# Two edits to TensorE's program: the first expert output ahead of the turned routing weights, and unread matmuls in the norm before the attention

**Trace summary.** One profiled execution on the slowest core, in us unless ns is written; L12 is line 12 of the kernel. 1 busy time (PEld: TensorE's weight loads), 2 busy tenths in 40 slices (PEclk: granted clock), 3 DMA queues, 4 the chain that ended last, 5 costly groups with the idle time before them and its releaser, 6 DMA issues. The chain is left out here.

```text
span 695.8 us, 6710 instructions; the slowest of 8 cores (682.5 to 695.8 us)
## 1 busy us (share of the span) xinstructions
PE 634.2 (91%) x1998; PEld 332.2 (48%) x1998; DVE 556.5 (80%) x607; ACT 445.2 (64%) x717; POOL 539.2 (77%) x235
## 2 busy tenths in 40 slices
PE   6859989998998998999899899749989999989998
PEld 3424334334333332433433333224567777668877
DVE  2079987997998899899999999998767787658345
ACT  1467855764884675686686597453448777539476
POOL 1079998898988999899999999996268899512066
PEclk8879998998998999999999999978999999989899
DMA  6072572324255140525323414510110000000000
GB/s 176 4 209 64 146 176 61 77 78 164 57 171 137 31 149 8 173 94 184 94 69 97 161 59 122 140 60 1 61 38 23 30 32 1 30 3 1 0 1 9
DMA packets 30408, 55.49 MB, mean 80 GB/s; under 512 B 4748, under 2 KB 6156, under 8 KB 30372
## 3 DMA queue, kind: packets, MB, share of 16 engines
q1 hardware_dynamic: 29508, 53.80, 26.7%
q10 hardware_dynamic: 864, 1.26, 0.8%
HBM read 54.39 MB, written 0.66 MB: 79 GB/s over the span
## 5 line engine op out<-in xcount | busy, mean ns | idle before, releaser
L1531 POOL TENSOR_TENSOR m_bx<-m_u,m_bb 128x1024 f32<-128x1024 f32 (+1 forms) x104 | 294.9, 2864 | 20.1 <-DVE m_u L1397 19.5
L1309 ACT ACTIVATE m_a_ps<-m_delta,m_aneg 128x512 f32<-128x512 f32 x256 | 170.8, 685 | 94.7 <-DVE m_h L1425 93.5
L1200 PE MATMUL m_y_ps<-m_pd,ident 128*128 128x512 f32 x352 | 182.3, 648 | 14.9 <-ACT m_y_ps L1321 13.2
L1425 DVE TENSOR_TENSOR_SCAN m_h<-m_a_ps,m_carry,m_bx 128x512 f32<-128x512 f32 x128 | 156.0, 1265 | 9.7 <-ACT m_a_ps L1309 7.9
L1425 DVE TENSOR_TENSOR_SCAN m_h<-m_a_ps,m_bx 128x512 f32<-128x512 f32 x128 | 148.3, 1206 | 16.2 <-ACT m_a_ps L1309 12.2
L543 POOL TENSOR_TENSOR f_gl<-f_g,f_gh 128x1024 fp32r<-128x1024 f32 (+1 forms) x48 | 103.6, 2172 | 32.5 <-ACT f_gh L521 32.1
L1200 PEld LDWEIGHTS m_y_ps<-m_pd,ident 128*128 128x128 f32 x352 | 64.8, 199 | 96.7 <-issue 66.4
L1436 DVE TENSOR_TENSOR m_pd<-m_h,m_c_ps 128x1024 f32<-128x1024 f32 x88 | 105.6, 1200 | 6.5 <-issue 2.6
L1541 POOL TENSOR_TENSOR m_pq<-m_h,m_cc 128x1024 f32<-128x1024 f32 x40 | 94.3, 2359 | 16.1 <-DVE m_h L1425 14.6
L1200 PE MATMUL m_y_ps<-m_pq,ident 128*128 128x512 f32 x160 | 76.4, 609 | 1.7 <-POOL m_pq L1541 1.7
L516 ACT ACTIVATE f_g<-f_h_ps,f_bias 128x512 f32<-128x512 f32 (+1 forms) x96 | 54.2, 610 | 36.2 <-PE f_h_ps L409 25.4
(11 more groups left out here) (217 smaller groups left out, 847.4 us busy)
## 6 DMA issues: line engine op xcount, KB each, us to landing
m_bb<-rows SPq DMA_DIRECT2D x128, 256.0 KB, 3.7
m_cc<-rows SPq DMA_DIRECT2D x40, 256.0 KB, 5.0
f_w<-in_ew SPq DMA_DIRECT2D x8, 512.0 KB, 3.4
m_cw<-in_cw SPq DMA_DIRECT2D x3, 512.0 KB, 4.7
m_wp<-in_wp SPq DMA_DIRECT2D x3, 386.5 KB, 4.0
a_w<-in_aw SPq DMA_DIRECT2D x1, 538.0 KB, 3.2
x<-in_x SPq DMA_DIRECT2D x2, 256.0 KB, 5.5
m_cw<-in_cw ACTq DMA_DIRECT2D x1, 512.0 KB, 8.6
```

The costliest lines, as they stand in the source:

```text
L1200: mm = pe.matmul(y_ps[:, h, :], k.ident[:], p[:, h, :], start=False, stop=(at == STATES), skip_group_check=True)
L1309: act.activation(a_ps[:, i % A_BANKS, :], m.delta[:, kk % CHUNKS, h, :], ACT.Exp, scale=m.aneg[:, h * STATES + n:h * STATES + n + 1]).then ...
L1425: dve.tensor_tensor_scan(m.h[:, g % H_RING, h, :], a_ps[:, (HALVES * g + h) % A_BANKS, :], m.bx[:, g % BX_RING, h, :], 0.0 if first else m ...
L1531: pool.tensor_tensor(m.bx[:, slot:slot + w], u, bb, ALU.mult).then_inc(s.bx, 1)
```

**Old kernel.**

| what | value |
|---|---|
| time of the kernel, median of 2 runs | 728.41 us (719.91 and 736.91) |
| profiled execution: time, span | 697.55 us, 695.8 us |
| spans of the 8 cores | 682.5 to 695.8 us |
| TensorE matmuls, busy share of the span | 634.2 us, 91% |
| VectorE, ScalarE, GpSimd, busy | 556.5, 445.2, 539.2 us |
| TensorE in 532 to 600 us (expert steps): busy, granted clock | 68.00 of 68.00 us, 1.00 |
| granted clock in 505.8 to 510.5 us / 510.5 to 515.2 us | 1.00 / 0.64 |
| granted clock in 604.5 to 610 us / 610 to 615.7 us | 1.00 / 0.50 |

**Task.**

```python
def _layernorm(x, axis=-1, eps=1e-05):
    m = jnp.mean(x, axis=axis, keepdims=True)
    v = jnp.var(x, axis=axis, keepdims=True)
    return (x - m) / jnp.sqrt(v + eps)
...
def _L0_ffn_ref(x, w_router, w1, b1, w2, b2):
    ...
    probs = jax.nn.softmax(xf @ w_router, axis=-1)
    topk_w, topk_idx = jax.lax.top_k(probs, TOP_K)
    mask = jax.nn.one_hot(topk_idx, NUM_EXPERTS, dtype=xf.dtype)
    weights = jnp.sum(topk_w[..., None] * mask, axis=1)
    h = jnp.einsum('te,ieh->tih', xf, w1) + b1
    h = jax.nn.gelu(h)
    out = jnp.einsum('tih,ihe->tie', h, w2) + b2
    out = jnp.sum(out * weights[..., None], axis=1)
...
x = x + _L0_attn_a_ref(_layernorm(x), ...)   # state-space layers
x = x + _L0_ffn_ref(_layernorm(x), ...)
x = x + _L0_attn_b_ref(_layernorm(x), ...)   # attention
x = x + _L0_ffn_ref(_layernorm(x), ...)
```

**Modification.** In the first expert stage the output matmuls of step 0 are issued ahead of the turning of chunk 0's routing weights, without the weight matmul inside them; that matmul now stands alone between the variances (`norm[2]`) and the spread (`norm[3]`) of chunk 1's norm. In the norm that leads to the attention, TensorE issues matmuls whose results nobody reads: three ahead of the wait for chunk 1's means, two behind the variances of chunk 0, seven behind those of chunk 1.

```diff
@@ ffn_tensor
         norm[0]()
         hidden(1)
         norm[1]()
+        output(0, with_weights=False)
         turn_weights(0, 0)
         norm[2]()
-        output(0, with_weights=True)
+        weights(0)
         norm[3]()
         hidden(2)
@@ TensorE's program
             for c in range(CHUNKS):
+                if c:
+                    busy(pe, f, f.h_ps[0][:], 3)
                 pe.wait_ge(e1.acc, all_tokens.last - CHUNKS + c + 1)
                 ln_mean(pe, l, k, ln, 2, c, x0)
-            ln_tensor(pe, l, k, ln, 2)
+            for c in range(CHUNKS):
+                ln_variance(pe, l, k, ln, 2, c)
+                busy(pe, f, bank[0], 2 if c == 0 else 7)
+            for c in range(CHUNKS):
+                ln_spread(pe, l, k, ln, 2, c)
             att_tensor(pe, at, k, a, f, xn, own_xn, l.out, norm_done(2, -1), io.own)
```

**After the run.** Run time went up by 4.4%.

The changed kernel takes 729.03 us (median of 11 runs, 724.53 to 776.65) against 726.27 us (10 runs, 698.66 to 793.40) for the kernel before in the same comparison; the ratio is 1.0435, 95% interval [1.0343, 1.0527]. The profiled execution took 707.64 us with a span of 705.8 us, against 697.55 and 695.8 us before. In that comparison all eleven timed executions of the changed kernel ran in a slower state, with a lower granted clock on some of the cores, and seven of the ten of the kernel before took at least 3% longer than its fastest, so 1.0435 is no clean size for the change. A second comparison of the same two kernels, told among the experiments, gave 1.009 [1.0057, 1.0122]; the two traces differ by 1.4%. Both intervals lie above 1, so the kernel became slower, by the second comparison by about 0.9%.

The account below looks back on a forecast made before the run. TensorE's chain of matmuls was taken to set the time; savings of 2.2 and 2 us made some 4.2 us. With the kernel before between 697.55 and 736.91 us, it predicted 724 us, between 696 and 737.

Parts of the forecast that it names:

- The output of the first expert in the wait for the routing weights: First expert stage: output fills TensorE's 2.82 us idle time; 3 us saved, clock may take 2.4 back, 2.2 counted.
- The unread matmuls in the norm: Norm ahead of the attention: unread matmuls hold the clock, saving 2.6 us; three chances in four, so 2 us.
- bad case: Clock falls at 610 us, seven unread matmuls push spread back 1.2 us, first stretch loses its gain: about 730 us.
- what the two edited stretches give back arrives at the end almost whole: After the state-space stage the experts run TensorE without a gap, so nearly all of some 4.2 us was to remain.
- The size of the sum: Savings of both stretches, 2.2 us and 2 us, together some 4.2 us, 0.6% of the time.

**Why the prediction was wrong: the gain came, and the next stage gave back more.**

The main cause first. The kernel became slower because TensorE's clock fell to 1.2 GHz inside the attention, where nothing had been edited, on 6 of 8 cores and for 27 to 31 us each. The attention's key units (eight groups of 16 matmuls of 36 columns) took 25.57 us in mean over the cores instead of 20.03, and its queries, up to the output projection, 12.34 us instead of 8.96: 8.9 us lost, where the two edited stretches had gained 3.5. With two unread matmuls behind each of the first four key units, and all else of the change kept, no core lost its clock in the attention before 651 us, and the ratio to the kernel before was 0.9987 [0.9956, 1.0018], where a comparison of the whole change without them had given 1.009 [1.0057, 1.0122].

Point by point:

- **The output of the first expert in the wait for the routing weights.** Forecast: 3 us saved, of which the clock might take up to 2.4 us back, 2.2 us in mean. The output fits into the wait of 2.8 us as forecast, and the stretch from the means of chunk 1 to its router logits went from 14.66 to 13.01 us, so 1.65 us. The clock did fall later, under the spread and the hidden matmuls (0.43 us each instead of 0.23): for 7 us on three cores, whose stretch took 13.7 to 13.9 us, and for 3.4 us on five, whose stretch took 12.4 to 12.6 us. The expert steps behind it took 0.49 us of the gain back.
- **The unread matmuls in the norm.** Forecast: 2 us, by a clock that they hold at full speed. The stretch from the norm's first means to the attention's first matmuls on its random features went from 13.49 to 11.65 us, so 1.84 us. The forecast's bad case, a fall at 610 us under the seven unread matmuls, happened on three cores (on the slowest they took 2.9 us; the stretch took 12.3 us on such a core instead of 11.3) and still left a gain.
- **That "what the two edited stretches give back arrives at the end almost whole".** This is the step that failed. It took the durations of the attention at full clock as given, because the trace before shows them so. They hold only if the clock holds there, and after the change it did not: key units and queries together took 8.9 us more. The unread matmuls of the norm did this. By themselves, without the moved output, they gave 1.0137 [1.0058, 1.0217]; the moved output by itself gave 0.9988 [0.9952, 1.0024].
- **The moment, not a debt.** That the clock was kept up in the norm is not what pulls it down later; what divides the cores that fall from those that do not is how long after the clock's last rise the key units begin. The kernel before, its norm untouched and its clock falling there as ever, but its key units put off by nine unread matmuls (1.9 us), lost the clock in them on 3 of 8 cores and took 1.0142 [1.0084, 1.0199] of its time. In the six traces without filled units (the two of this document, three variants, and the changed one again), the clock of 34 cores fell in the norm. Of these, 12 began the key units 11.7 to 12.3 us after the clock's rise, and all 12 fell again in them; 22 began them 9.2 to 11.5 or 12.4 to 12.6 us after it, and none fell in them. The kernel before lies at 9.3 to 10.4 us on all its cores, the changed kernel at 12.0 to 12.2 us on its three. And with the first units filled, three cores at 12.0 us did not fall, and two others held full clock from 520 to 694 us, through expert steps, norm and attention.
- **The size of the sum.** 4.2 us were forecast, and the two stretches gave 1.65 + 1.84 = 3.5 us in mean. With the first key units filled in both kernels, so that neither falls early in them, the ratios are 0.9987 and 1.0039, which puts the change at 3.7 us, with intervals that allow 0.3 to 7 us. The sum was near for the two stretches and left out the stage behind them.
- **The bad case of 730 us.** That it lies next to the 729.03 us measured is chance: it was a fall in the norm together with a lost gain in the first stretch, and on the cores where that fall came the norm still got shorter.

The Trainium skill, page "TensorE: Matmul & The Clock Gate", section "What's actually happening", says that activity releases the throttle and that the activity window is "free-running": it does not start with the kernel. The traces bear the first out only in part: on the slowest core of the changed kernel the clock stood at 0.50 for 30.3 us with TensorE busy in 30.25 of them, so being busy alone did not release it here. The second fits that under one and the same program six cores fell in the key units and two did not, but no run here shows it.

What stays open: why just these moments are bad; and why the first comparison showed 1.0435 [1.0343, 1.0527] where the traces and a second comparison, 1.009 [1.0057, 1.0122], show 1 to 1.5%.

**What to carry to other kernels.**

A stage that runs at full clock in one trace may do so by luck of its moment (here 1.9 us later was enough to lose it on 3 of 8 cores): before shifting it, look at how thin TensorE's work is there, and read the granted clock on all cores, not on the slowest alone. When unread matmuls are put into one wait, the next thin stretch may need them as well; two wide matmuls per unit cost 1.85 us here and kept away falls of some 12 us per core. A change's own stretches can be shorter by most of what was forecast (3.5 of 4.2 us here) while the kernel gets slower, so the sum has to go on to the end of the program.

**What the runs showed of the hardware that was not expected.**

A TensorE that is always busy can run at half clock: 30.25 of 30.3 us were busy at 0.50, and the 23.9 us before that fall were busy for 23.84 us at 1.00. Once it had fallen in the key units, the clock came back on none of the 21 cores concerned (in four traces) before the last query matmul, but 2.3 to 5.6 us behind it, when six wide matmuls in a row (2.71 us) had begun or were done; that the last four key units have two wide matmuls each did not bring it back. At half clock such a unit takes 5.1 us (3.26 + 1.01 + 0.85) instead of 2.7 us (1.71 + 0.54 + 0.43). A fall at that place lasted 27 to 31 us, while a fall in the norm lasted 7 us or 3.4 us. And the moment divides sharply: key units that began 11.5 us after the clock's rise in the norm kept it, at 11.7 us they lost it, at 12.4 us they kept it again.
